# SyncE loads W2 of slot 1 and the weights of slots 2 and 3 behind TensorE's progress count instead of GpSimd's

### What does this kernel compute?

```
h = embed_table[x] @ proj_up.T
h = h + attention(layernorm(h))                  # linear, no softmax
n = layernorm(h)
pg = softmax(n @ Wg + bg)                        # 4 groups, the best 2 are taken
pe = softmax(n @ We + be)                        # 4 experts in each, the best 1 is taken
out = sum over the 2 chosen experts of weight * (gelu(n @ W1[g,e] + b1[g,e]) @ W2[g,e] + b2[g,e])
h = h + layernorm(out @ Wp + bp) * gamma + beta
```

### Which lines change?

Both semaphores count up to 3 in the stretch in question. SyncE's waits for `pool_passed` become waits for `pe_passed` with the same numbers, and `pool_passed` with GpSimd's additions to it goes away. Everything else is as it was.

```diff
-        pool_passed = sem("pool_passed")
@@ SyncE
             for t in range(SLOTS):
                 if t > 1:
-                    sp.wait_ge(pool_passed, t)
+                    sp.wait_ge(pe_passed, t)
                 e = sp.value_load(expert[0:1, bass.ds(t, 1)], min_val=0, max_val=EX - 1)
                 load_w1(e, t)
                 if t == 1:
-                    sp.wait_ge(pool_passed, t)
+                    sp.wait_ge(pe_passed, t)
                 load_w2(e, t)
@@ GpSimd
             for t in range(SLOTS):
                 gather(t)
-                pool.sem_inc(pool_passed, 1)
```

### What does the profiler show before the change?

How to read it: one execution, slowest core, us unless ns; L and a number is a source line. 1 busy time by engine, 2 the same in 40 slices (tenths; PEclk the granted TensorE clock), 3 DMA queues, 4 the chain that set the end, 5 groups by cost and what they waited for, 6 DMA issues and landing times.

```text
span 290.3 us, 8714 instructions
## 1 busy us (share of the span) xinstructions
PE 244.0 (84%) x3013; PEld 226.9 (78%) x3013; DVE 131.6 (45%) x491; ACT 117.6 (41%) x436; POOL 124.8 (43%) x152
## 2 busy tenths in 40 slices
PE   7889993307379999999999999999999999369860
PEld 6677762006379999999999999999999999359750
DVE  7638887897053352332233233223322322212796
ACT  4355566215023344334424433443343344235960
POOL 5775550840524447556655664455445422200000
PEclk9999998555559999999999999999999999975995
DMA  4411441417998983899265265992595210085023
GB/s 78 81 29 24 107 110 44 119 46 180 238 248 200 260 216 93 212 229 221 79 148 164 59 154 154 237 228 77 133 234 164 71 54 27 28 250 186 28 81 110
DMA packets 55035, 39.20 MB, mean 135 GB/s; under 512 B 30131, under 2 KB 52165, under 8 KB 55013
## 3 DMA queue, kind: packets, MB, share of 16 engines
q1 hardware_dynamic: 50004, 26.51, 38.6%
q0 software_dynamic: 5008, 12.43, 15.0%
HBM read 30.36 MB, written 8.55 MB: 134 GB/s over the span
## 4 chain that ended last, share of the span: by engine, by line
PE 54%; issue 16%; DVE 10%; POOL 7%; DMA 5%; ACT 5%; POOLq 0%; SPq 0%; DVEq 0%; ACTq 0%
PE pA L1223 21%; PE pY L1236 18%; POOL y_rows L506 3%; POOL xg L500 3%; DMA xg<-x_rows,token_of 2%; PE pY L1143 2%; PE pX L1210 2%; PE pA L1159 2%; DMA ys<-y_rows 2%; DVE ys L1012 2%; PE pY L1144 2%; DVE ys L1017 2%; PE pY L1167 1%; PE pY L1087 1%; PE pY L1044 1%
## 5 line engine op out<-in xcount | busy, mean ns | idle before, releaser
L653 ACT ACTIVATE hT<-pA,b_s 128x128 f32<-128x128 f32 x234 | 64.7, 375 | 112.7 <-PE pA L1223 112.7
L1223 PE MATMUL pA<-xs,W_s 64*128 64x128 f32 x1404 | 90.0, 279 | 0.9 <-DVE xs L947 0.8
L1223 PEld LDWEIGHTS pA<-xs,W_s 64*128 64x128 f32 x1404 | 84.7, 192 | 1.1 <-issue 1.1
L1236 PE MATMUL pY<-W_s,hT 64*128 64x192 f32 x936 | 83.8, 323 | 1.0 <-DVE yo L976 1.0
L1236 PEld LDWEIGHTS pY<-W_s,hT 64*128 64x128 f32 x936 | 76.4, 187 | 1.1 <-issue 1.1
L506 POOL DMA_INDIRECT y_rows<-yo,dest_of x39 | 38.6, 990 | 74.1 <-DVE yo L976 74.1
L974 DVE COPY yo<-pY 128x192 f32<-128x192 f32 x39 | 14.0, 358 | 107.4 <-PE pY L1236 107.4
L500 POOL DMA_INDIRECT xg<-x_rows,token_of x41 | 39.9, 973 | 25.8 <-issue 9.0
L947 DVE COPY xs<-pX 128x192 f32<-128x192 f32 x82 | 25.3, 350 | 12.3 <-PE pX L1210 9.3
L463 POOL TENSOR_SCALAR x<-h,mu,rs 128x192 f32<-128x192 f32 x16 | 16.5, 1038 | 16.4 <-DVEq L856 8.3
L1210 PEld LDWEIGHTS pX<-ident,xg 64*128 64x128 f32 x246 | 16.3, 141 | 5.9 <-issue 5.9
(11 more groups left out here) (241 smaller groups left out, 265.7 us busy)
## 6 DMA issues: line engine op xcount, KB each, us to landing
W_s<-in_L_ffn_W_dram SPq DMA_DIRECT2D x30, 288.0 KB, 4.3
W_s<-in_L_ffn_W_dram SPq DMA_DIRECT2D x15, 576.0 KB
x_rows<-x SPq DMA_DIRECT2D x16, 192.0 KB, 2.7
ys<-y_rows SPq DMA_DIRECT2D x8, 384.0 KB, 5.7
out_dram<-ys SPq DMA_DIRECT2D x8, 192.0 KB, 1.9
xg<-x_rows,token_of POOLq DMA_INDIRECT x41
y_rows<-yo,dest_of POOLq DMA_INDIRECT x39
emb<-n_L_tok_embed_table_dram,ids POOLq DMA_INDIRECT x16, 2.5
```

What stands on the lines that cost most here:

```text
L653: ins = nc.scalar.activation(hT[v][:, j * P:(j + 1) * P], units(v, j), ACT.Gelu, bias=b1_s[u][:, j:j + 1])
L1223: mm = pe.matmul(units(v, n * HB + j), W1_s[u][rows, g, j * P:(j + 1) * P], xs[v][rows, g, :], start=(g == 0 and j == 0), stop=(g == DG - ...
L1236: mm = pe.matmul(pY[n][:, 0:D], hT[v][rows, j * P:(j + 1) * P], W2_s[u][rows, j, :], start=(j == 0), stop=(j == HC - 1))
```

### How long did it take before?

| | us |
|---|---|
| median of 3 runs | 294.81 |
| lowest, highest run | 291.74, 296.34 |
| the profiled execution | 292.14 |
| its span, first to last instruction | 290.3 |
| TensorE busy | 244.0 (84%) |
| VectorE, ScalarE, GpSimd busy | 131.6, 117.6, 124.8 |
| bytes moved | 39.20 MB |
| mean granted TensorE clock | 0.908 |

### Faster or slower?

Faster: a run takes 1.2% less time than it did.

| | before | changed |
|---|---|---|
| median of 21 runs each, us | 293.96 | 290.95 |
| lowest, highest run | 289.03, 296.35 | 286.31, 300.94 |
| profiled execution: span | 290.3 | 292.9 |
| ratio, changed to before | | 0.988, 95% interval 0.984 to 0.992 |

The changed kernel is about 1% faster in this series, with wider scatter. Every ratio in this text is taken from the runs within 1.5% of the fastest of their own kernel, so it can differ from the ratio of the medians. The changed kernel's profiled execution (294.74 us) is one of its slower ones, which helps here: it shows both what is gained and what is given back.

What follows compares the result with a forecast made beforehand. The prediction took TensorE's loop, started by gather 0's landing behind W2 of slot 1, as the bound. Landing 2.8, weights 0 and clock 0 gave 2.8 us off 294.81: 292.0 us, range 288.6 to 295.0.

Steps and rivals of the forecast that it cites:

- What bounds the kernel: TensorE's unbroken loop starts when gather 0 lands, so its end moves one for one; W2 of slot 1 delays that gather.
- the landing: First term: gather 0 lands earlier without W2 of slot 1 ahead of it; gain 2.8 us, bounds 2.2 and 3.5.
- Rival C: Gather 0's first byte still comes at 77.0 although W2 of slot 1 is moved; time 294.8 us; chance 9%.
- The rule of packet turns: Each DMA engine alternates between queues packet by packet, so moving W2 of slot 1 would gain near 0.
- The weights: Second term: later weights up to W1 of slot 3 stay hidden behind TensorE's work; 0 us, cover 0 to 3.7.
- the bound from SyncE's side: Estimate for W1 of slot 3: third wait passes by 82.6, then issues and 4.3 us transfer; lands 88.7 to 91.2.
- Rival D: Slower: `up(3)` waits for W1 of slot 3, landing after 95.2; at 150 GB/s 2.7 us slower, 297.5; chance 5%.
- The clock: Third term: TensorE's rise from 1.2 to 2.4 GHz keeps its 6.7 us distance from gather 0's landing; 0 us.
- A: TensorE's clock rises early after the shorter pause; gain 2.8 + up to 2.3 = 5.1 us, time 289.7; chance 17%.
- B: TensorE's clock rise stays at 86.4 despite the earlier landing; gain 1.4 us, time 293.4; chance 11%.
- The sum: Whole kernel: 2.8 + 0 + 0 = 2.8 us gained, giving 292.0 us on the median's scale, ratio 0.99.

Runs made afterwards that it cites:

- one wait: Changed kernel with SyncE waiting only once, for gather 0's landing before W2 of slot 1; slots 2 and 3 without own waits; ratio 1.002, median 290.71 us.
- GpSimd's third count: Kernel before, but W2 of slot 1 and slot 2 wait for GpSimd's third issue count, slot 3 for the fourth; ratios 0.996 and 0.989.
- the order of need: Changed kernel with later weights loaded as TensorE needs them, after one landing wait: 0.989, 0.991; or after GpSimd's third count: 0.989, 0.9965.

### Why was the prediction right, and where it was not?

The time came inside the range, 1.05 us below the 292.0, and the ratio 0.988 beside 0.99. The 292.0 hung on a median of three runs, 294.81; against the median of all 21, 293.96, the gain of the first series is 3.0 us where 2.8 was forecast. That agreement is partly luck: one of the two terms that carried it was wrong.

**What bounds the kernel, and the landing: right.** 2.8 us were forecast, and the profiles give 7.21 - 4.33 = 2.9, and 2.4 and 2.8 in the other two. The mechanism is there too. This is the changed kernel's DMA view, 73.9 to 76, where the software queue isn't listed, and then 76 to 77; the gather was issued at 73.85:

```profile
q1 hardware_dynamic: 398, 0.46, 113.7%
...
q0 software_dynamic: 30, 0.14, 80.5%
```

The software queue began to move within 3.2 us of the gather's issue; in the kernel before it had moved nothing 4.5 us after it, at 77.0. Rival C has fallen: the time from issue to landing drops as bytes ahead are taken away (7.2 to 7.7 with W2 of slot 1, or 6.7 with W1 of slot 2 held; 4.3 to 5.5 without W2 of slot 1; 3.2 without W1 of slot 1 too). The rule of packet turns, from the Trainium skill's page "DMA: Bandwidth & Descriptors" ("Queues, rings and completion order"), would have left nothing to gain; the earlier trace rows decided rightly against it as a guide to this queue.

**The weights: wrong, the term was not 0.** The steps that failed are sizes. This is the changed kernel's DMA view from the landing to the end of the hole, 78.2 to 97.2:

```profile
DMA packets 4978, 3.98 MB, mean 210 GB/s; under 512 B 1764, under 2 KB 4714, under 8 KB 4975
...
W_s<-in_L_ffn_W_dram SPq DMA_DIRECT2D x4, 576.0 KB, 8.9
W_s<-in_L_ffn_W_dram SPq DMA_DIRECT2D x6, 288.0 KB, 10.0
xg<-x_rows,token_of POOLq DMA_INDIRECT x6
...
y_rows<-yo,dest_of POOLq DMA_INDIRECT x2
```

I had put 3.15 MB up to slot 3's W1; 3.98 MB moved until `up(3)` started. The list shows what I left out: gathers 5 to 8, two scatters, W2 of slot 3, and the first renewal, which SyncE issued at 91.81. A part of these was issued behind the W1 that `up(3)` waits for and moved all the same: SyncE's queue moved 2.87 MB, and the four loads that I had counted are 2.36. I had 203 to 256 GB/s, and it was 210, near the lower end. The half-fed start has only a small part in that: it was 182 GB/s from 78.2 to 81.05 and 214 after. Mainly it is the 0.83 MB, 4.0 us at 210 GB/s. In all it took 19.0 us against my 12.3 to 15.5. And the bound from SyncE's side used, 4.3 us from issue to landing, the median over the whole kernel; under this backlog it is 10.0. It left out the bias of slot 3 as well, which goes out 2.5 us behind W1 and counts on the same semaphore. The issue itself I had at 82.6 - 76.9 = 5.7 us after the landing, and it was 84.88 - 78.18 = 6.7, since SyncE was issuing slot 2 until then (its W2 at 83.58).

Rival D, to which I gave 5% and asked for a landing 18.3 us after gather 0's, is what two of the three executions show: `up(3)` starts 19.0, 18.1 and 19.1 us after that landing. It did not show in the median as a slower kernel, and its gap before `up(3)` was 3.34, 0.70 and 3.35 us. The weights were as late in all three, though. From the issue of gather 0, `up(3)` starts after 97.21 - 73.85 = 23.4, 96.87 - 73.97 = 22.9 and 97.49 - 73.97 = 23.5 us. What differs is when TensorE was ready for it: 20.0, 22.2 and 20.2 us after that issue, and the late one is the execution whose clock rose late, 10.7 us after the landing and not 6.4 or 6.6. So the gap is what the clock leaves of it.

**The clock: no term of the change, and no constant.** The rise came 6.7 and 10.4 us after the landing in the kernel before, 6.4, 10.7 and 6.6 in the changed one, so neither A nor B is the change's doing. What I did not count is that a hole costs twice: after the two holes of 3.3 us in the loop the clock fell, 1.7 us more, and after the ten of 0.4 to 2.5 us it did not. That is no threshold. Where the clock stood at 1.0 ahead of the first transpose, it fell after waits for gather 0 of 2.4 us too (one wait: TensorE idle for 2.41 us until 77.98, clock at 0.5 from 78.85 on).

**The sum.** 2.8 less 0 was forecast. The profiles have 2.9 less 5.1, 2.4 less 1.6, and 2.8 less 5.1, and the three series 0.988, 1.001 and 0.997. The change as such is worth between nothing and 1%.

The two kinds of rise tell more than the mean. In the kernel before `up(3)` starts with the clock, 95.18 - 72.48 = 22.7 us after gather 0's issue with the early rise and 98.72 - 73.85 = 24.9 with the late one; in the changed kernel it starts with the weights, 22.9 to 23.5. Up to the last `down` the changed kernel takes 177.7 and 177.8 against 175.4 with the early rise, so it loses 2.3 to 2.4 us, and 176.7 against 177.6 with the late one, so it gains 0.9. These are five executions. What stays open is how often each rise comes, and so why the first series showed the better end.

**Better than both.** The gain is at the issue order and the loss at the wait. Behind GpSimd's third count or in the order of need, six series gave 0.989 to 0.9965; their medians, 288.65 to 290.40, are 1.8 to 3.5 us below that of the kernel before beside them, while the changed kernel's were 3.0 below in the first series and 0.5 below and 0.5 above in its two repeats. With identical code at 0.994 once, I take the direction as shown by the six and the traces together, and not the size, nor which of the three is best.

### What carries over to other kernels?

When a transfer on the critical path stands in a queue of bytes, it is enough to issue it ahead of the rest; waiting for its landing leaves the engines half fed, and everything behind it is late by the bytes not moved. When a load is to be delayed, first add up all bytes due until its user needs it, gathers, scatters and renewals included, at the lowest rate that a saturated stage shows, and not with a median latency from a kernel that is mostly quiet. A cover of 0 to 3.7 us over such an estimate is no cover.

### What did the runs show of the hardware?

- A queue of bytes served almost in order of issue across SyncE's and GpSimd's queues: gather 0 took 7.2 to 7.7, 4.3 to 5.5 and 3.2 us as the weights issued ahead of it shrank. Only almost: with weights issued 1.3 to 1.4 us behind it, it took 4.9 to 5.5 us, with all further weights held until it had landed, 4.3 to 5.2.
- A 288 KB load took a median of 4.3 us over the whole kernel before and 10.0 us in the backlog of the changed one.
- Full clock came 4.4 to 6.7 us after gather 0's landing in nine executions and 10.4 to 12.6 us after it in five, in the same kernel too (6.7 and 10.4).
- Identical code differed by 0.6% between two places of one series, and executions by up to 4 us outside the loop: from the start of the last `down` to the end it took 38.2 to 42.5 us. The granted clock from 252 to 270 us was 0.91 where it took 38.2, and 0.62 to 0.72 where it took 41.0 or more.
